# The last cycle of a coupling on GpSimd alone, operand rows in two halves, and one load of x moved forward

## What was changed

The scaling, the two multiplications and the two additions of the third cycle leave ScalarE and VectorE. GpSimd does all five, one after the other, for the first half at beat 28 of the coupling and for the second half at step 0 of the next attention. The DMAs that lay the rows are twice as many and half as large: the first half of them carries head pairs 0 to 3 and the second pairs 4 to 7 (the weights' columns are permuted on the host for that), and the max units of pairs 0 to 3 wait for the first half alone. At the start the load of x of batch 1 stands ahead of the rows of batch 0.

```diff
-LAST_TWIST, LAST_UPDATE = 2, 5
+LAST_BEAT, LAST_STEP = 28, 0
...
-                i, side, n = 1 - at // 12, at // 6 % 2, at % 6
-                top = 64 * side + DH * n
-                e.dma_start((q_rows, k_rows)[i][top:top + DH, slot, :, :],
-                            parts[64 * side:64 * side + 64, i, TERMS[n][i], :]).then_inc(
-                                rows_q1[slot] if (i, side) == (0, 1) else rows_kq0[slot], 16)
+                half, i, side, n = at // 24, 1 - at // 12 % 2, at // 6 % 2, at % 6
+                top, source = 64 * side + DH * n, 64 * side + 32 * half
+                e.dma_start((q_rows, k_rows)[i][top:top + DH, slot, 4 * half:4 * half + 4, :],
+                            parts[source:source + 32, i, TERMS[n][i], :]).then_inc(rows_laid[slot][half], 16)
...
# sync_program
-                if valid(b + 2) and b + 2:
...
+                if valid(b + 2) and b + 2 >= 2:
+                    load_x(b + 2)
...
-                    if 0 <= b < N - 1 and n % 2 == 0 and n < 48:
-                        lay_row(b + 1, n // 2)
+                    if 0 <= b < N - 1 and n < 48:
+                        lay_row(b + 1, n)
...
                     if b + 2 == 0 and j == FIRST_ROWS:
-                        lay_first_rows(0)
+                        load_x(1)
+                        lay_first_rows(0, 0)
+                        lay_first_rows(1, 0)
+                        lay_first_rows(1, 1)
...
# tensor_program, max_unit
                 if u % UNITS == 0:
-                    e.wait_ge(rows_kq0[slot], 18 * 16 * (b // 2 + 1))
-                    e.wait_ge(rows_q1[slot], 6 * 16 * (b // 2 + 1))
+                    e.wait_ge(rows_laid[slot][0], 24 * 16 * (b // 2 + 1))
+                if u % UNITS == 2 * PER_GROUP:
+                    e.wait_ge(rows_laid[slot][1], 24 * 16 * (b // 2 + 1))
...
# scalar_program, layer_out and the attention loop
-                    if (cycle, c) != (2, 1):
+                    if cycle < 2:
                         scale_coupling(b, cycle, l)
...
-                        if valid(b - 2) and (n, two) == (0, 1):
-                            scale_coupling(b - 2, 2, CYCLE - 1)
...
# vector_program (gpsimd_program has the same removals)
-                    if valid(b - 2) and n == LAST_TWIST:
-                        twist(b - 2, 2, 1)
-                    if valid(b - 2) and n == LAST_UPDATE:
-                        update(b - 2, 2, 1)
...
-                        for at in range(3):
+                        for at in range(2):
...
# gpsimd_program
+            def last_half(b, c):
+
+                cols = slice(c * BANK, (c + 1) * BANK)
+                real, other = state[:, b % 2, 0, cols], state[:, b % 2, 1, cols]
+                e.wait_ge(hid_done, end_of(b, 2, 4, c))
+                finished(e.tensor_scalar(couple[:, c, :], couple[:, c, :], ar_token[:, 0:1], shift[:, 0:1], ALU.mult,
+                                         ALU.add))
+                if c == 0:
+                    e.wait_ge(state_a_done, 4 * b + 4)
+                    e.wait_ge(state_b_done, 4 * b + 4)
+                else:
+                    e.wait_ge(last_added, 2 * b + 1)
+                e.tensor_tensor(couple[:, 2, :], couple[:, c, :], other, ALU.mult)
+                finished(e.tensor_tensor(couple[:, 3, :], couple[:, c, :], real, ALU.mult))
+                e.tensor_tensor(real, real, couple[:, 2, :], ALU.add)
+                e.tensor_tensor(other, other, couple[:, 3, :], ALU.subtract).then_inc(last_added, 1)
...
+                    if valid(b - 2) and n == LAST_STEP:
+                        last_half(b - 2, 1)
...
+                        if j == LAST_BEAT:
+                            last_half(b - 1, 0)
```

More of the change, by code:

```diff
@@ L152, in attention_ffn_program @@
         x_loaded, mid_stored, out_stored = sem("x_loaded"), sem("mid_stored"), sem("out_stored")
-        rows_kq0 = [sem(f"rows_kq0_laid{i}") for i in range(2)]
-        rows_q1 = [sem(f"rows_q1_laid{i}") for i in range(2)]
+        rows_laid = [[sem(f"rows_laid{i}{half}") for half in range(2)] for i in range(2)]
         max_turned, max_rows_laid = sem("max_turned"), sem("max_rows_laid")
@@ L180, in attention_ffn_program @@
         shift_ready, twist_a_done, state_a_done = sem("shift_ready"), sem("twist_a_done"), sem("state_a_done")
+        last_added = sem("last_added")
         rstd_done = [sem(f"rstd_done{i}") for i in range(4)]
@@ L275, in lay_row, with lay_first_rows @@
                         e.wait_ge(pv_done, step_of(b - 1, 0))
-                i, side, n = 1 - at // 12, at // 6 % 2, at % 6
-                top = 64 * side + DH * n
-                e.dma_start((q_rows, k_rows)[i][top:top + DH, slot, :, :],
-                            parts[64 * side:64 * side + 64, i, TERMS[n][i], :]).then_inc(
-                                rows_q1[slot] if (i, side) == (0, 1) else rows_kq0[slot], 16)
-            def lay_first_rows(side):
+                half, i, side, n = at // 24, 1 - at // 12 % 2, at // 6 % 2, at % 6
+                top, source = 64 * side + DH * n, 64 * side + 32 * half
+                e.dma_start((q_rows, k_rows)[i][top:top + DH, slot, 4 * half:4 * half + 4, :],
+                            parts[source:source + 32, i, TERMS[n][i], :]).then_inc(rows_laid[slot][half], 16)
+            def lay_first_rows(half, side):
                 for part in range(3):
@@ L287, in lay_first_rows @@
                         if i:
-                            e.wait_ge(const_pool, 4)
+                            e.wait_ge((const_pool, ones_laid)[side], (4, 1)[side])
                         for n in (n for n, term in enumerate(TERMS) if term[i] == part):
[L291 to L294, removed]
+                            top, source = 64 * side + DH * n, 64 * side + 32 * half
+                            e.dma_start((q_rows, k_rows)[i][top:top + DH, 0, 4 * half:4 * half + 4, :],
+                                        parts[source:source + 32, i, part, :]).then_inc(rows_laid[0][half], 16)
             for i in range(4):
@@ L318, in sync_program, with load_x @@
             load(ar[:, :], a["ar"].partition_broadcast(P))
+            def load_x(b):
+                e.wait_ge(xT_done, 2 * b)
+                if valid(b - 5):
+                    e.wait_ge(out_stored, 16 * (b - 4))
+                e.dma_start(x_in[:, :, :], x_dram[b]).then_inc(x_in_loaded, 16)
             done = 0
             for b in range(-2, N + 2):
-                if valid(b + 2) and b + 2:
[L324 to L327, removed]
+                if valid(b + 2) and b + 2 >= 2:
+                    load_x(b + 2)
                 for n in range(STEPS):
@@ L478, in turn_back @@
                 if j % 2 == 0:
-                    e.wait_ge(state_a_done, 6 * b + 5 + j // 2)
-                    e.wait_ge(state_b_done, 6 * b + 5 + j // 2)
+                    e.wait_ge(last_added, 2 * b + j // 2 + 1)
                 ps = misc_bank(fin_evac, 4 * b + j + 1)
@@ L513, in coupling @@
                     else:
-                        e.wait_ge(state_a_done, 6 * b + 2 * cycle - 1 + c)
-                        e.wait_ge(state_b_done, 6 * b + 2 * cycle - 1 + c)
+                        e.wait_ge(state_a_done, 4 * b + 2 * cycle - 1 + c)
+                        e.wait_ge(state_b_done, 4 * b + 2 * cycle - 1 + c)
                     for k in range(2):
@@ L623, in take_qk @@
                     slot = (b - 1) % 2
-                    e.wait_ge(rows_kq0[slot], 18 * 16 * ((b - 1) // 2 + 1))
-                    e.wait_ge(rows_q1[slot], 6 * 16 * ((b - 1) // 2 + 1))
+                    for half in range(2):
+                        e.wait_ge(rows_laid[slot][half], 24 * 16 * ((b - 1) // 2 + 1))
                 if i == 1:
@@ L631, in take_qk, with lay_first_rows @@
                 e.activation(parts[:, i, 0, cols], ps, ACT.Copy).then_inc(qk_evac, 1)
-            def lay_first_rows(side):
+            def lay_first_rows():
                 for part in range(3):
@@ L641, in lay_first_rows @@
                         for n in (n for n, term in enumerate(TERMS) if term[i] == part):
[L642 to L645, removed]
+                            e.dma_start((q_rows, k_rows)[i][64 + DH * n:64 + DH * n + DH, 0, 0:4, :],
+                                        parts[64:96, i, part, :]).then_inc(rows_laid[0][0], 16)
             def split_mid(b, i, h):
@@ L724, in layer_out @@
                 if layer == 4:
-                    if b or cycle:
-                        e.wait_ge(twist_a_done, 6 * b + 2 * cycle - 1 + c)
-                        e.wait_ge(twist_b_done, 6 * b + 2 * cycle - 1 + c)
+                    if cycle:
+                        before = 4 * b + 2 * cycle - 1 + c
+                        e.wait_ge(twist_a_done, before)
+                        e.wait_ge(twist_b_done, before)
+                    elif b:
+                        e.wait_ge(last_added, 2 * b - 1 + c)
                     e.activation(couple[:, c, :], ps, ACT.Tanh, bias=b4_half[:, 0:1],
```

(20 more changed lines are left out.)

## The computation

```python
def attn(x, Wq, Wk, Wv, Wo, bo):             # x: (16, 1024, 256); 16 heads of 8
    left = x[..., :128]
    q, k, v = (( left @ W.T).reshape(16, 1024, 16, 8) for W in (Wq, Wk, Wv))
    att = softmax(einsum('nqhd,nkhd->nqkh', q, k) / 4, axis=2)
    return einsum('nqkh,nkhd->nqhd', att, v).reshape(16, 1024, 128) @ Wo.T + bo

def ffn(x):
    gf = global_net(x.mean(axis=1, keepdims=True))   # 3 small layers, sigmoid
    out = x
    for _ in range(3):                               # three cycles
        tf = coupling_net(out)                       # 256-256-128-64-1: 3 GELU layers, sigmoid
        coupling = 0.1 + adaptive_range * (0.7 * gf + 0.3 * tf - 0.5) * 2.0
        o_r, o_i, p_r, p_i = split(out, 4, axis=-1)
        out = out + coupling * concatenate([p_r, -p_i, -o_r, o_i], axis=-1)
    return out

x = x + layernorm(attn(layernorm(x)))
x = x + layernorm(ffn(layernorm(x)))
```

## Baseline

| what | value |
|---|---|
| median of 3 runs | 3632.47 us (3632.46 to 3636.25) |
| profiled execution | 3631.04 us, its span 3629.2 us, mean granted TensorE clock 0.977 |
| PE (TensorE) busy | 3408.4 us, 94% |
| DVE (VectorE) busy | 3045.7 us, 84% |
| ACT (ScalarE) busy | 2955.3 us, 81% |
| POOL (GpSimd) busy | 879.9 us, 24% |
| chain that ended last | PE 65%, ACT 14%, DVE 13%, issue 5%, POOL 2%, DMA 1% |

### Profiler output for the unedited kernel

How to read it: one execution, slowest core, us unless ns; L and a number is a source line. 1 busy time by engine, 2 the same in 40 slices (tenths; PEclk the granted TensorE clock), 3 DMA queues, 4 the chain that set the end, 5 groups by cost and what they waited for, 6 DMA issues and landing times.

```text
span 3629.2 us, 55858 instructions
## 1 busy us (share of the span) xinstructions
PE 3408.4 (94%) x19968; PEld 1005.0 (28%) x19968; DVE 3045.7 (84%) x5741; ACT 2955.3 (81%) x3900; POOL 879.9 (24%) x1257
## 2 busy tenths in 40 slices
PE   3998999999999999999999999999999999999986
PEld 1222232322323232232322323232232323223232
DVE  3998989888898988989888898988889898898821
ACT  2676979798897978979798897979889798896974
POOL 2103040320504123050411405032050412304033
PEclk6998999999999999999999999999999999999998
DMA  3111112021220302112031211302112031211001
GB/s 70 35 29 38 25 41 34 25 46 29 46 29 25 54 21 56 31 41 34 25 51 24 50 26 32 52 26 48 29 45 30 26 54 21 41 34 25 3 24 35
DMA packets 68883, 127.86 MB, mean 35 GB/s; under 512 B 34048, under 2 KB 35456, under 8 KB 60544
## 3 DMA queue, kind: packets, MB, share of 16 engines
q1 hardware_dynamic: 65440, 105.95, 14.8%
q0 software_dynamic: 2304, 16.78, 2.6%
q10 hardware_dynamic: 864, 1.57, 0.3%
HBM read 34.61 MB, written 33.55 MB: 19 GB/s over the span
## 4 chain that ended last, share of the span: by engine, by line
PE 65%; ACT 14%; DVE 13%; issue 5%; POOL 2%; DMA 1%; SPq 0%; ACTq 0%; POOLq 0%; DVEq 0%
PE heads_ps L419 23%; PE ring_ps L386 14%; PE scoresT_ps L404 10%; DVE max_parts L812 10%; PE scoresT_ps L517 8%; ACT p_sb L596 4%; PE scoresT_ps L522 3%; PE ring_ps L448 2%; DVE stats L823 1%; ACT headsT L605 1%; ACT x_in L609 1%; ACT couple L710 1%; PE scoresT_ps L525 1%; ACT couple L729 1%; DMA k_rows<-parts 1%
## 5 line engine op out<-in xcount | busy, mean ns | idle before, releaser
L812 DVE TENSOR_REDUCE max_parts<-ring_ps 128x1 f32<-128x512 f32 x3729 | 2362.5, 683 | 281.4 <-PE ring_ps L386 230.3
L596 ACT ACTIVATE p_sb<-scoresT_ps 128x1024 f32<-128x1024 f32 x2048 | 1976.3, 1024 | 164.3 <-PE scoresT_ps L404 141.2
L386 PE MATMUL ring_ps<-k_rows,q_rows 48*128 48x512 bf16 x3729 | 1087.1, 386 | 40.0 <-DVE max_parts L812 29.2
L419 PE MATMUL heads_ps<-p_sb,v_sb 128*9 128x512 f32 x8192 | 1078.5, 599 | 19.0 <-ACT headsT L605 12.9
L404 PE MATMUL scoresT_ps<-q_rows,k_rows 51*128 51x512 bf16 x4096 | 1018.9, 385 | 12.0 <-ACT p_sb L596 7.9
L386 PEld LDWEIGHTS ring_ps<-k_rows,q_rows 48*128 48x128 bf16 x3729 | 269.4, 94 | 1311.8 <-DVE max_parts L812 1184.7
L964 POOL CAST max_wide<-max_all 128x16 bf16<-128x16 f32 x128 | 25.1, 196 | 1858.4 <-DVE max_all L818 1856.9
L517 PE MATMUL scoresT_ps<-state,w 128*128 128x512 f32 x768 | 385.1, 625 | 9.1 <-issue 4.8
L718 ACT ACTIVATE p_sb<-scoresT_ps,b 128x512 f32<-128x512 f32 x192 | 131.4, 684 | 184.9 <-PE scoresT_ps L517 184.6
L404 PEld LDWEIGHTS scoresT_ps<-q_rows,k_rows 51*128 51x128 bf16 x4096 | 211.7, 93 | 241.6 <-ACT p_sb L596 213.7
L419 PEld LDWEIGHTS heads_ps<-p_sb,v_sb 128*9 128x9 f32 x8192 | 124.3, 88 | 307.8 <-issue 295.8
(11 more groups left out here) (161 smaller groups left out, 2803.5 us busy)
## 6 DMA issues: line engine op xcount, KB each, us to landing
q_rows<-parts SPq DMA_DIRECT2D x186, 128.0 KB
k_rows<-parts SPq DMA_DIRECT2D x186, 128.0 KB
x_sb<-in_x SPq DMA_DIRECT2D x16, 1024.0 KB, 4.8
out<-x_sb SPq DMA_DIRECT2D x16, 1024.0 KB, 3.9
out<-x_in POOLq DMA_DIRECT2D x16, 1024.0 KB, 7.9
x_in<-in_x SPq DMA_DIRECT2D x15, 1024.0 KB, 5.9
q_rows<-max_rows SPq DMA_DIRECT2D x512, 3.0 KB
max_rows<-max_wide SPq DMA_TRANSPOSE x128, 2.3
```

The source lines that it names most:

```text
L386: e.matmul(ring_bank(max_taken, u + 1), q_rows[rows, slot, pair, h * BANK + qb * P:h * BANK + (qb + 1) * P], k_rows[rows, slot, pair, kh * ...
L419: m = e.matmul(heads_ps[32 * j:32 * j + DH + 1, :], v_sb[:, b % 2, kb, 4 * (group % NG) + j, 0:DH + 1], p_sb[:, n % 2, j, :], start=(kb == ...
L596: e.activation(p_sb[:, n % 2, 2 * two:2 * two + 2, :].rearrange("p h n -> p (h n)"), scoresT_ps[:, 2 * two * BANK:(2 * two + 2) * BANK], A ...
L812: e.tensor_reduce(max_parts[:, gi % 2, kh, col:col + 1], bank_of(max_taken, u + 1), AX.X, ALU.max).then_inc(max_taken, 1)
```

## A guess before measuring

TensorE was taken to bound the kernel, with other engines holding it up where the change acts. Gains of 35 us at boundaries and 16 us at the start, less 2 us at the end, gave 49 us: 3584 us, between 3566 and 3606 us.

## On the chip

The kernel now needs 1.5% less time.

The changed kernel takes 3578.57 us (median of 4 runs, 3576.95 to 3579.21) against 3632.47 us (3630.94 to 3636.25). The ratio is 0.9849, 95% interval 0.9832 to 0.9866: 54 us or 1.5% less. The prediction was 3584 us.

The account below looks back on a forecast made before the run.

Parts of the forecast that it names:

- its sum of 49 us: Whole kernel: 35 us at the boundaries plus 16 us at the start less 2 us at the end.
- The start: Start of the kernel: first max unit near 53 us instead of 69.55 us, a gain of 16 us.
- The boundaries: Boundaries of passes in the steady state: 2.5 us saved at each of 14, 35 us in all.
- 21.7 us for the first eight steps of a pass: Attention at a pass's begin: first eight steps take about 21.7 us, TensorE busy 20.2 us; other eight steps about 16.1 us.
- the scaling of 0.81 us: Coupling, ahead of the attention: ScalarE's scaling of 0.81 us is on the chain; removing it gives 0.7 us per boundary.
- The rest, 1.8 us by the forecast: Each boundary: ScalarE's second scaling and VectorE's four operations removed, 1.8 us together.
- the slower clock would remain: First steps of a pass: TensorE's slower granted clock remains, as does the filling of the pipeline.
- GpSimd's longer run off the path: Steady state: GpSimd's ten operations in a row cost nothing; its next task and the state's next reading come later.
- The strongest way to slower: GpSimd slows VectorE's maxima or delays their cut, 3 us net per boundary; start gives nothing: about 3675 us; slower 0.04.
- The end: End of the kernel: one engine does the last half where two shared it, 2 us lost.

## Afterwards

### Why the prediction was right, and where its terms were off

**What made the kernel 54 us faster.** Two things. At each boundary of two passes VectorE no longer multiplies and adds amid its maxima: with the scalings still on ScalarE, the first eight steps of the attention took 16.5 us instead of 18.5 us at full clock. GpSimd's part as a whole, with the rows and x as before, took the kernel from 3629.81 to 3595.62 us, 34 us. At the start TensorE's first max unit waits for half of the rows, with x of batch 1 loaded ahead: the kernels with and without these two differ by 17 us (3595.62 and 3578.57 us). In the traces the 54.3 us are, each rounded, 16.3 us up to the first exponential, 0.9 us in the first two passes, 32.6 us at the last 14 boundaries and 4.6 us behind the attention of the last batch. The forecast had 16, nothing, 35 and a loss of 2: its sum of 49 us was near because the boundaries gave 2.4 us less and the end 6.6 us more.

**The start, forecast as a first max unit at 53 us and a gain of 16 us: right.** It came at 53.0 us, and the first exponential came 16.3 us earlier (103.8 to 87.5 us). It needed both parts. x ahead alone gave 6 us. Halved rows alone gave TensorE its first unit at 52.8 us but left VectorE waiting for x until 72.4 us, and that kernel took 3605.13 us, 9.5 us more than with neither.

**The boundaries, forecast as 2.5 us at each of 14, 35 us in all: the sum nearly right, its split wrong.** Between the first exponentials of batches 2 and 15 the passes became 2.4 us shorter (2800.3 to 2768.7 us in 13 passes), and the first steps of batch 15 another 1.0 us. The forecast took 21.7 us for the first eight steps of a pass against 16.1 us for later ones; that window held nine steps and was one with the lower clock. Eight took 19.3 us there and 18.5 us at full clock, so there was less to gain than its rows seemed to say.

I had taken 0.7 us from the scaling of 0.81 us that ScalarE did in the coupling, because the chain of waits ran over it. That term was mis-sized: the coupling became only 0.3 us shorter (82.14 to 81.88 us). The GELU behind the scaling cannot begin before TensorE has finished its layer. Before, it began with no idle time; in the changed kernel ScalarE idles 0.47 us ahead of it. First the line of before, then that of after:

```profile
2044.33 0.68 ACT L720 ACTIVATE p_sb<-scoresT_ps,b 128x512 f32<-128x512 f32 x1
```

```profile
2008.84 0.69 ACT L724 ACTIVATE p_sb<-scoresT_ps,b 128x512 f32<-128x512 f32 x1 [0.47 <-PE scoresT_ps L528]
```

The rest, 1.8 us by the forecast, is 2.6 us at full clock (18.5 to 15.9 us): 2.0 us of VectorE's two operations in the attention and 0.6 us of ScalarE's scaling amid the exponentials (15.9 us without it, 16.5 us with it; with VectorE's operations left in place, moving it gave 0.4 to 0.6 us). VectorE's two operations in the coupling were worth nothing. The forecast said that the slower clock would remain, and it did: it fell at 7 of 14 boundaries instead of 6, and each fall cost more, 1.6 us where it had been 0.7 to 1.0 us. That took back about 6 us (7 x 1.6 less 3 x 1.0 and 3 x 0.7). A coupling in which the clock fell in the changed kernel alone took back another 1.7 us. So at full clock a boundary gave 2.9 us instead of the 2.5 us forecast, and on average 2.3 us: that the 35 us came near is partly luck.

**GpSimd's longer run off the path: right.** It idles 3.27 us between the end of its last half and the next cut of the maxima. The strongest way to slower, VectorE's maxima slowed by GpSimd or the cut delayed, did not come: a maximum lasts 684 ns on average, as before (683 ns).

**The end, forecast as a loss of 2 us: wrong in sign.** Behind the attention of the last batch the kernel is 4.6 us faster. The loss that I had in mind is there but off the path: the last half is ready 2.7 us later, while the eviction that waited for the store of the batch before comes earlier, since GpSimd now issues that store ahead of its last half; together they cost 0.3 us. The gain lies ahead of the very end, in the couplings of the last two batches, and no step of the forecast had it. The largest pieces seen in it are TensorE's clock: twice, eight first-layer matmuls ran in 3.70 us that had taken 6.14 and 6.30 us, while two other runs of them became 0.9 and 1.1 us longer. How much of the 4.6 us is the clock and how much the removed work is not shown. It is not one lucky trace: from the first exponential of the last batch to the end, the traces of all five kernels in which GpSimd alone multiplies and adds for the last cycle took 282.9 to 286.4 us, that of the kernel before 290.4 us and that with only the scalings moved 288.9 us.

**The scaling on ScalarE or GpSimd.** With the scalings back on ScalarE the kernel took 3582.2 us, 3.6 us more than the changed kernel, and its fastest run 3576.11 us, less than the changed kernel's fastest. So nearly the whole gain comes without moving the scalings. With only the scalings moved to GpSimd, and VectorE's operations left, the kernel took 3640.61 us, 11 us more than before: each pass at full clock was about 0.6 us shorter (18.0 to 18.2 us instead of 18.5 us in the first eight steps, 0.2 us in the coupling), but the clock fell at 10 of 14 boundaries. A change that shifts a pause of TensorE by half a microsecond can thus cost more by the clock than it saves; why the clock fell more often stays open.

### What to carry to other kernels

Where two engines are each nearly full in a stage, an operation that a third engine can do alone is worth moving even if it takes that engine nearly twice as long (1.26 us for 0.69 us here); ask what it stands between (here, maxima that TensorE's banks wait for), and place it on the idle engine directly behind the task whose end it can afford. A share of the chain of waits is an upper bound: what comes behind the removed piece may wait for somebody else (0.8 us on the chain, 0.3 us gained). At a start that waits for loads, order them by who waits in program order, and split the largest, but both together: with the rows halved and x left behind them, VectorE's wait for x took the whole gain back (3605.13 us, against 3595.62 us with neither and 3578.57 us with both).

### What the runs showed of the hardware

An operation of VectorE with two inputs in SBUF did not run beside one of GpSimd that also reads two from there. In the end of the kernel before, VectorE's update took 0.69 us and GpSimd's, begun 0.05 us after it, 1.76 us; alone, GpSimd's takes 1.26 us. In the attention GpSimd began 0.03 us earlier, and then GpSimd's took 1.28 us and VectorE's 1.80 us:

```profile
3599.75 0.69 DVE L861 TENSOR_TENSOR state<-state,couple 128x512 f32<-128x512 f32 x1 [1.15 <-POOL couple L1007]
3599.80 1.76 POOL L1015 TENSOR_TENSOR state<-state,couple 128x512 f32<-128x512 f32 x1
```

Sharing the two halves of an update between the engines therefore saves little over doing them one after the other, and it takes VectorE's time: 1.80 us for work of 0.69 us. The Trainium skill, page "SBUF — State Buffer", section "SBUF: two separate sides", says that the two engines share a port pair under an exclusive lock, for which a VectorE operation with two inputs in SBUF contends with a GpSimd operation that reads SBUF, and that the one that comes second is blocked for the whole of the other's operation. The trace agrees: GpSimd's operation of 1.28 us and then about 0.5 us of VectorE's own.

VectorE's maxima, which read TensorE's results in PSUM, ran beside GpSimd's operations at their usual pace (eleven in 7.21 us, 0.66 us each, with GpSimd at work in the first 4 us).

The granted clock of TensorE fell to 1.2 GHz at some boundaries and not at others, though a pass has the same instructions each time: at every second boundary in the changed kernel, and at two neighbouring ones of every five in the kernel before. The timed runs of one kernel differ in their mean granted clock: with the scalings on ScalarE the trace shows the fall at one of the last 14 boundaries, in a run of 3576.11 us with a mean of 0.982, while the other three runs took 3582.08 to 3582.49 us with a mean of 0.978. That the falls at the boundaries make this difference is an inference, as only the first run has a trace.
